# A GRU and an RK4 oscillator: weights by gate, first state ahead of the first point, GRU's second step in the first integration step

### Which function is being tuned?

```python
# layer 1: GRU over x, with a residual
r = sigmoid(x_t @ W_ir + b + h @ W_hr + b)
z = sigmoid(x_t @ W_iz + b + h @ W_hz + b)
n = tanh(x_t @ W_in + b + r * (h @ W_hn + b))
h = (1 - z) * n + z * h
x_t = x_t + h
# layer 2: FitzHugh-Nagumo oscillator, RK4 with DT = 0.01, driven by x_t, with a residual
dq = q - q**3 / 3 - p + x_t + tanh(q) @ coupling.T + bias
dp = EPSILON * (q + ALPHA - BETA * p)
q, p = clip(rk4(q, p, dq, dp))       # four evaluations, one after the other
out_t = x_t + q
```

### What does the change do?

The loads of `wih` and `whh`, one for each half of the input features before, become seven in the order update gate, reset gate, candidate; each piece is rounded and split when it lands. The gates of step 0 follow this order. The load of `x` from time step 4 on waits until the coupling matrix has landed. The state of GRU step 0 is computed, and rounded, ahead of the first point, and its first products stand ahead of that point's coupling. In integration step 1 the whole of GRU step 1 is done, with its state's products behind the last point. Step 2 has its own order. The candidate of steps 3 and later is written to PSUM (`n_ps`, in the bank of `ps_q_even`).

```diff
@@ sync
+                sp.dma_start(wih[:, k, Z], wih_in[:, k, Z]).then_inc(ld_ih_z[k], 16)
+            sp.dma_start(whh[:, :, Z], whh_in[:, :, Z]).then_inc(ld_hh_z, 16)
...
+            sp.dma_start(whh[:, :, N], whh_in[:, :, N]).then_inc(ld_hh_n, 16)
+            sp.dma_start(wih[:, :, N], wih_in[:, :, N]).then_inc(ld_ih_n, 16)
             sp.dma_start(coup[:, :, :], coup_in).then_inc(ld_coup, 16)
...
+            sp.wait_ge(ld_coup, 16)
             sp.dma_start(x[:, 4 * W :], x_in[:, 4:, :].rearrange("p t w -> p (t w)")).then_inc(ld_x, 16)
@@ tensor, before the first step
+            pe.wait_ge(g0_tz, 1)
+            x_part(ps_z, z_cols, 1)
             pe.wait_ge(g0_tr, 1)
             x_part(ps_r, r_cols, 1)
-            pe.wait_ge(g0_tz, 1)
-            x_part(ps_z, z_cols, 1)
             pe.wait_ge(g0_npre, 1)
             x_part(ps_i, n_cols, 1)
             bias_of_h(ps_h)
+            pe.wait_ge(g0_h1, 1)
+            h_part(ps_r, r_cols, (1,))
+            h_part(ps_h, n_cols, (1,))
@@ tensor, body
                     if first:
                         if s == 1:
-                            reset_and_candidate_of_h(g0_h1, g0_h2, 1)
+                            pe.wait_ge(g0_h2, 1)
+                            h_part(ps_r, r_cols, (2,)).then_inc(g1_r, 1)
+                            h_part(ps_h, n_cols, (2,)).then_inc(rh_ready, 1)
                             update_of_h()
                         if s == 2:
                             reset_of_x(i)
-                            update_of_x(i)
+                            candidate_of_x(i)
                         if s == 3:
-                            candidate_of_x(i)
+                            reset_and_candidate_of_h(i)
                     elif i == LATE:
                         if s == 0:
-                            reset_and_candidate_of_h(h1_ready, h2_ready, i - 1)
+                            update_of_x(i - 1)
+                            update_of_h()
                         if s == 1:
-                            update_of_h()
                             reset_of_x(i)
+                            candidate_of_x(i)
                         if s == 2:
-                            candidate_of_x(i)
+                            reset_and_candidate_of_h(i)
+                        if s == 3:
                             update_of_x(i)
-                        if s == 3:
-                            reset_and_candidate_of_h(h1_ready, h2_ready, i)
                             update_of_h()
@@ scalar, candidate
-                act.activation(n[:, :], npre[:, :], ACT.Tanh, scale=1.0 / WSCALE).then_inc(n_ready, 1)
+                act.activation(n_of(i), npre[:, :], ACT.Tanh, scale=1.0 / WSCALE).then_inc(n_ready, 1)
@@ vector, head (rests of the pieces, in the order of the loads)
+                low(wih2[:, k, Z], wih[:, k, Z], wih1[:, k, Z], hi_ih_z, k + 1, lo_ih_z)
...
+            low(wih2[:, :, N], wih[:, :, N], wih1[:, :, N], hi_ih_n, 1, lo_ih_n)
...
+            low(cp2[:, 1, :], coup[:, 1, :], cp1[:, 1, :], hi_coup, 2, lo_coup)
...
             stt(nzb[:, :], z[:, :], 1.0, n[:, :], ALU.subtract, ALU.mult).then_inc(g0_nzb, 1)
+            dve.wait_ge(g0_xbzh, 1)
+            stt(point_x[:, :], xbzh[:, :], STEP[0] / WSCALE, point_c[:, :], op1=ALU.subtract).then_inc(point_x_ready, 1)
             dve.wait_ge(g0_nzb, 1)
-            stt(q1, nzb[:, :], -STEP[0], point3[:, :]).then_inc(q_ready[1], 1)
             dve.tensor_tensor(h_of(0), zh[:, :], nzb[:, :], ALU.subtract).then_inc(g0_h, 1)
+            dve.wait_ge(point_x_ready, 1)
+            stt(point_n[:, :], nzb[:, :], -STEP[0], point_x[:, :]).then_inc(point_n_ready, 1)
+            dve.tensor_tensor(seed1_x[:, :], xbzh[:, :], seed1_p[:, :], ALU.add).then_inc(seed1_x_ready, 1)
+            dve.wait_ge(c_ready[0], 1)
+            dve.wait_ge(point_n_ready, 1)
+            stt(q1, ps_first[:, 0:W], STEP[0] / WSCALE, point_n[:, :]).then_inc(q_ready[1], 1)
@@ vector, body, first step: point 3 and end
+                if first:
+                    new_share(i)
...
                 if first:
-                    recovery(2, i, q2, pacc[1][:, :], pacc_ready[1], pacc[2][:, :], pacc_ready[2])
+                    state(i)
+                    third_recovery(i)
...
                 tanh_rest(3, i)
+                if first:
+                    add_drive(i)
```

More of the change, by code:

```diff
@@ L112, in build @@
         q1, q2, q3 = ps_q_odd[:, 0:W], ps_q_even[:, 0:W], ps_q_odd[:, 0:W]
-        sq_first, praw = ps_q_even[:, W : 2 * W], ps_q_even[:, 2 * W : 3 * W]
+        sq_first, praw, n_ps = (ps_q_even[:, k * W : (k + 1) * W] for k in (1, 2, 3))
         ld_small, ld_x1, ld_x, ld_coup = sem("ld_small"), sem("ld_x1"), sem("ld_x"), sem("ld_coup")
-        ld_wih, ld_whh = [sem(f"ld_wih{k}") for k in range(2)], [sem(f"ld_whh{k}") for k in range(2)]
+        ld_ih_z, ld_hh_z, ld_ih_r = [sem(f"ld_ih_z{k}") for k in range(2)], sem("ld_hh_z"), sem("ld_ih_r")
@@ L118, in build @@
+        ld_hh_r, ld_hh_n, ld_ih_n = sem("ld_hh_r"), sem("ld_hh_n"), sem("ld_ih_n")
         ones, picked, tables = sem("ones"), sem("picked"), sem("tables")
[L119 to L123, removed]
+        hi_x0, hi_coup, hi_b, hi_h = (sem(k) for k in ("hi_x0", "hi_coup", "hi_b", "hi_h"))
@@ new lines, in build @@
+        lo_x0, lo_coup, lo_b, lo_h = (sem(k) for k in ("lo_x0", "lo_coup", "lo_b", "lo_h"))
+        hi_ih_z, hi_hh_z, hi_ih_r, hi_hh_r, hi_hh_n, hi_ih_n = (
+            sem("hi_" + k) for k in ("ih_z", "hh_z", "ih_r", "hh_r", "hh_n", "ih_n"))
+        lo_ih_z, lo_hh_z, lo_ih_r, lo_hh_r, lo_hh_n, lo_ih_n = (
+            sem("lo_" + k) for k in ("ih_z", "hh_z", "ih_r", "hh_r", "hh_n", "ih_n"))
+        g0_r, g0_tr, g0_hn, g0_in, g0_z, g0_tz, g0_zs, g0_rh, g0_npre, g0_n, g0_zh, g1_r = (
+            sem(k) for k in ("g0_r", "g0_tr", "g0_hn", "g0_in", "g0_z", "g0_tz", "g0_zs", "g0_rh", "g0_npre", "g0_n", "g0_zh", "g1_r"))
@@ L148, in build @@
         H = N3 // 3
-        whh_pieces = [(0, slice(0, 2 * H)), (0, slice(2 * H, N3)), (1, slice(0, H)), (1, slice(2 * H, N3)), (1, slice(H, 2 * H))]
+        R, Z, N = (slice(g * H, (g + 1) * H) for g in range(3))
         def x_pair(c, part):
@@ L165, in build, with n_of @@
         LATE = 2
+        def n_of(i):
+            return n[:, :] if i <= LATE else n_ps
         def steps(body):
@@ L205, in _ @@
             pool.wait_ge(picked, 4)
+            pool.wait_ge(lo_coup, 1)
             for s in (2, 3):
@@ L245, in half_outputs, with output @@
                 pool.tensor_tensor(two(outb, c), xc, two(hist_h, c), ALU.add).then_inc(y_ready, 1)
-            def body(i, last_gru=False, last=False):
-                first = i == 1
-                if i == LATE:
[L250 to L259, removed]
+            def output(t):
+                pool.wait_ge(y_ready, t // 2 + 1)
+                pool.tensor_tensor(outb[:, at(t)], outb[:, at(t)], hist_q[:, at(t)], ALU.add).then_inc(out_ready, 1)
@@ new lines, in x_low @@
+            def x_low(c):
+                pool.wait_ge(xhi_ready, c)
+                pool.tensor_tensor(x_pair(c, 1), two(x, c).rearrange("p (t w) -> p t w", t=2), x_pair(c, 0),
+                                   ALU.subtract).then_inc(xlo_ready, 1)
+            def body(i, last_gru=False, last=False):
+                if i == 1:
+                    pool.wait_ge(t2_ready[2], i)
+                    kept_share(i)
+                    pool.wait_ge(t2_ready[3], i)
+                    state_rest(i)
+                    return
+                pool.wait_ge(t2_ready[0], i)
+                base_with_drive(2, i)
+                base_with_drive(3, i)
+                base_with_q0(2, i)
+                pool.wait_ge(t2_ready[1], i)
+                if i == LATE:
+                    base_with_q0(3, i)
+                    kept_share(i)
+                else:
+                    if not last:
@@ L272, in body @@
+                if i == LATE:
+                    half_outputs(0)
+                if not (last_gru or last):
+                    state_rest(i)
+                if i != LATE:
+                    output(i - 2)
                 if last:
@@ L275, in body @@
                 pool.wait_ge(t2_ready[3], i)
[L276 to L280, removed]
-                    half_outputs((i - 1) // 2)
[L282 to L286, removed]
+                if i % 2 == 1:
+                    half_outputs((i - 1) // 2)
+                elif i // 2 + 1 < T // 2:
+                    x_low(i // 2 + 1)
+                if i == LATE:
+                    output(0)
             steps(body)
@@ L312, in x_products, with x_of_first @@
                         last = mm(ps, half, wih1, k, tile, xk[1], False)
+                return last
+            def x_of_first(ps, first_tile, part):
+                for half in range(HALVES):
+                    tile = first_tile + half
+                    for k in range(2):
+                        xk = [xhl[:, bass.ds(p * W + k * B, B)] for p in range(2)]
```

(182 more changed lines are left out.)

90 lines of the change are left out of this document (35 added, 55 removed).

### Where does the old version spend its time?

How to read it: one execution, slowest core, us unless ns; L and a number is a source line. 1 busy time by engine, 2 the same in 40 slices (tenths; PEclk the granted TensorE clock), 3 DMA queues, 4 the chain that set the end, 5 groups by cost and what they waited for, 6 DMA issues and landing times.

```text
span 163.0 us, 10691 instructions
## 1 busy us (share of the span) xinstructions
PE 135.2 (83%) x4098; PEld 123.6 (76%) x4098; DVE 151.6 (93%) x944; ACT 113.5 (70%) x635; POOL 82.7 (51%) x262
## 2 busy tenths in 40 slices
PE   0168698999898999999989998998899999998642
PEld 0158688888888888888888888887888888898431
DVE  0799899999999999999999999999999999999973
ACT  3794677677776767677776867676777767676650
POOL 5042465655555555655556454555455555555440
PEclk9999959755955865675595576598585567559555
DMA  4940000000000000000010000000000000000000
GB/s 147 414 172 4 8 4 20 6 6 20 4 22 6 16 4 20 6 6 20 6 22 4 16 4 22 4 6 20 8 20 4 18 4 20 6 6 20 4 18 16
DMA packets 5570, 4.70 MB, mean 29 GB/s; under 512 B 4496, under 2 KB 4752, under 8 KB 5520
## 3 DMA queue, kind: packets, MB, share of 16 engines
q1 hardware_dynamic: 5376, 3.87, 7.5%
q10 hardware_dynamic: 144, 0.16, 0.3%
HBM read 2.98 MB, written 1.05 MB: 25 GB/s over the span
## 4 chain that ended last, share of the span: by engine, by line
PE 48%; DVE 24%; ACT 18%; issue 6%; DMA 3%; DVEq 0%
PE ps_c_first L295 21%; ACT t L471 10%; PE ps_c_other L295 10%; DVE ps_q_odd L623 7%; PE ps_i L295 5%; DVE ps_q_even L623 5%; ACT sp L461 5%; PE ps_z L295 5%; PE ps_r L295 4%; DVE p L815 3%; DMA small<-small_dram 3%; DVE cub L623 3%; ACT sq L474 2%; DVE whh L623 1%; DVE wih L623 1%
## 5 line engine op out<-in xcount | busy, mean ns | idle before, releaser
L295 PE MATMUL ps_c_first<-t,cp 128*128 128x32 bf16 (+1 forms) x768 | 34.6, 187 | 12.2 <-ACT t L471 9.8
L295 PEld LDWEIGHTS ps_c_first<-t,cp 128*128 128x128 f16 x768 | 28.0, 103 | 18.2 <-ACT t L471 14.6
L295 PE MATMUL ps_c_other<-t,cp 128*128 128x32 bf16 (+1 forms) x768 | 34.6, 187 | 4.3 <-ACT t L471 2.6
L295 PEld LDWEIGHTS ps_c_other<-t,cp 128*128 128x128 f16 x768 | 28.0, 103 | 9.3 <-ACT t L471 5.6
L627 DVE TENSOR_TENSOR t<-t 128x64 f16<-128x64 f32 x128 | 29.0, 227 | 2.3 <-ACT t L471 0.9
L227 POOL TENSOR_TENSOR base_d<-sp,drive 128x64 f32<-128x64 f32 x62 | 18.6, 322 | 22.1 <-DVE t L627 22.1
L471 ACT ACTIVATE t<-ps_q_odd 128x64 f32<-128x64 f32 x64 | 14.3, 224 | 15.6 <-DVE ps_q_odd L623 13.7
L461 ACT ACTIVATE sp<-p 128x64 f32<-128x64 f32 x64 | 15.7, 247 | 10.1 <-DVE p L815 10.0
L295 PE MATMUL ps_r<-xhl,wih 128*128 128x32 f16 x384 | 15.2, 183 | 8.1 <-DVE wih L623 8.1
L295 PE MATMUL ps_r<-h,whh 128*128 128x32 f16 x384 | 20.5, 186 | 0.5 <-DVE whh L623 0.3
L232 POOL TENSOR_TENSOR base_q<-sq,base_d 128x64 f32<-128x64 f32 x62 | 20.0, 322 | 1.6 <-ACT sq L461 0.9
(11 more groups left out here) (102 smaller groups left out, 405.9 us busy)
## 6 DMA issues: line engine op xcount, KB each, us to landing
out_dram<-outb SPq DMA_DIRECT2D x15, 64.0 KB, 1.6
x<-x_dram SPq DMA_DIRECT2D x1, 896.0 KB, 7.1
wih<-wih_dram SPq DMA_DIRECT2D x2, 384.0 KB, 4.2
whh<-whh_dram SPq DMA_DIRECT2D x2, 384.0 KB, 5.3
coup<-coup_dram SPq DMA_DIRECT2D x1, 256.0 KB, 5.9
small<-small_dram ACTq DMA_DIRECT2D x1, 161.0 KB, 4.1
x<-x_dram SPq DMA_DIRECT2D x1, 64.0 KB, 5.4
out_dram<-outb SPq DMA_DIRECT2D x2, 32.0 KB, 1.5
```

The costliest lines, as they stand in the source:

```text
L295: return pe.matmul(ps[:, half * B : (half + 1) * B], w[:, k, tile * P : (tile + 1) * P], mov, start=start, stop=True, skip_group_check=True)
```

### How fast was the old version?

| | before |
|---|---|
| median of 3 runs | 165.25 us (164.99 to 165.28) |
| profiled execution: its time, its span | 164.72 us, 163.0 us |
| mean granted TensorE clock | 0.688 of full |
| VectorE busy | 151.6 us, 93% |
| TensorE busy | 135.2 us, 83% |
| ScalarE busy | 113.5 us, 70% |
| GpSimd busy | 82.7 us, 51% |
| chain that ended last | TensorE 48%, VectorE 24%, ScalarE 18%, issue 6%, DMA 3% |

### What did the forecast say?

The prediction took the serial recurrence to bind the kernel: time of the first integration point plus 32 step lengths. Gains of 1.3 - 0.1 + 0.9 + 0.1 = 2.2 us off 165.25 gave 163.0 us, range 161.8 to 164.2.

### What happened to the run time?

The kernel now needs 1.1% less time.

| | before | changed |
|---|---|---|
| median | 165.12 us (4 runs, 164.82 to 165.28) | 163.20 us (4 runs, 163.01 to 163.41) |
| ratio to before | | 0.9886, 95% interval 0.9866 to 0.9906 |
| profiled execution: span | 163.0 us | 161.5 us |
| mean granted TensorE clock | 0.688 | 0.678 |
| first point written at | 13.34 us | 13.60 us |

A forecast was written before the change was run, and what follows sets the result against it.

The forecast's parts named there:

- Steps 2 and 3: Excess of 1.49 us over step 4, from the GRU's second step and state products; 0.9 us counted as saved.
- The head: Up to the first point: splitting by gates from 4.95 us moves it from 13.34 to about 12.05, gaining 1.3 us.
- The way to the other side: Candidate weights land some 2 us late, TensorE's load eats the gain in steps 1 to 3: about 165.8; slower, 0.04.
- TensorE's load ahead of step 1: At the first point TensorE is still busy with next inputs and half the state product, giving back some 0.1 us.
- The late steps: Steady steps: reading the candidate from PSUM may shorten its 0.30 us product on VectorE; 0.1 us in all.
- Holding back the late inputs: Loads: frees bandwidth only for weights that mostly landed in time; 0.

### Why the time was right and its parts were not

The prediction gave 163.0 us, and 163.2 was measured. The kernel became 1.92 us faster. The main cause is the new order of the GRU's work around steps 1 to 3, together with the state formed and multiplied ahead of the first point: with the candidate left in SBUF, everything else in the change took the kernel from 165.17 to 164.13 us (ratio 0.9926). Steps 2 and 3 fell from 5.59 and 5.00 us to 5.08 and 4.49. The second cause is the candidate in PSUM: done alone on the kernel before, it took the time from 164.82 to 164.41 us.

- **The head was to give 1.3 us and lost 0.26: this step failed.** It added 4.5 us of splits, 2.0 of small operations and 0.6 for the last matmuls and the candidate from 4.95 us on, as if each weight were there when wanted. VectorE started at 4.16 and split at 4.44 us in place of 6.46, but then idled 1.45 us until the third load, landed at 6.3 us, was rounded. The small operations were mis-sized too: counting each operation until the next one starts, splits took 4.8 us and small operations 3.2, against 3.1 in the kernel before, so the 2.0 came from no row. The candidate of step 0 started at 12.00 us, as it had at 11.99, and the first point moved from 13.34 to 13.60 us: between the two, three operations on tiles in SBUF ran beside GpSimd's work and took 0.34, 0.36 and 0.46 us, where such operations took 0.22 to 0.23 before. The way to the other side that the prediction named, candidate weights that land late, occurred in another form: the third load came late. When the same program, but for the candidate's place in later steps, ran with that load 0.26 us later, its first point came 0.27 later. Longer runs in the loads (2 KB for 1 KB) brought the third load 0.3 us forward and the fourth back, left the first point at 13.61 us, and gave 0.9883 of before, against 0.9886. The Trainium skill, "DMA: Bandwidth & Descriptors", Specifications, puts the least transfer for full rate at 512 B. The trace agrees in part: with runs of 1 KB it shows 338 GB/s from 5.1 to 6.4 us, but only 173 from 3.3 to 5.1; what slowed the transfers there stays open.
- **Steps 2 and 3 were to give 0.9 of their 1.49 us excess, and gave 1.02.** The reason given held: the wait for the rounded state and the 36 state matmuls ahead of step 3 are gone; 26 matmuls stand there now, and the rounded state that they need is there long before. The prediction missed that this is tied to the head. With the old head and the new steps, steps 2 and 3 were as short, but step 1 grew to 4.71 us from its first point, against 3.90; that kernel took 164.79 us against 165.17 (ratio 0.9972). In that step the reset gate's state products had to go behind a coupling, which shows as a wait of 0.31 us; another wait, of 0.54 us, is for the most part put to no engine. With the new head and the old steps the kernel took 165.02 against 165.17, with two waits in step 2, 0.34 and 0.57 us, that nothing in the profile explains. So neither half gave more than about 0.4 us, which the candidate in PSUM, that both had, gave alone; but why they gave so little is shown only for the 0.31 us.
- **TensorE's load ahead of step 1 was to cost 0.1 us.** Step 1 grew by 0.19 from its first point to its end, but this load is not shown as the reason: with the same head and the old order of the steps, step 1 took 3.62 us, less than the 3.71 of before. The growth came with the new order inside step 1.
- **The late steps were to give 0.1 us: mis-sized.** They gave 0.9 in the profiles. The prediction read that TensorE had no gap beside a product of 0.30 us, in a stretch where the clock was low; where it was high, 0.82 to 0.85 granted, TensorE was done sooner and the product of 0.30 us held the second point back: the point came 0.61 us after the start of its coupling, and 0.56 with the product at 0.21. Such steps took 4.50 us in place of 4.55. Leaving the long steps aside, the late steps gained 0.40 us; with the place changed alone they gained 0.28 in its profile, and the time 0.41. The 0.40 is the upper end: without the long steps, steps 4 to 32 took 131.56 to 131.76 us in the six profiles with the candidate in PSUM, and 131.82 and 131.96 in the two with it in SBUF; one of the six, that with the late inputs not held back, had no step under 4.51. What PSUM spares the product is shown by the traces, though no run tested it: the product ran beside an operation of GpSimd in every late step, and beside GpSimd VectorE's operation was lengthened only when both its sources lay in SBUF. ScalarE's write went from 0.26 to 0.23 us. The Trainium skill, "ScalarE: Activation LUTs", Step-by-step, says that ScalarE writes PSUM faster than SBUF, with which this agrees.
- **The other 0.5 us of the late steps lies in single long steps**, whose excess over 4.55 us was 0.81 us before and 0.29 after. They seem bound to the arrangement of the program: the step of 4.88 us recurred as 4.89 at the same step when only the candidate's place was changed, and the 24th step took 4.68 to 4.73 us in all six kernels with the new head or the new steps, 4.54 and 4.56 in the other two. Their cause wasn't tested, and no part of the time saved is assigned to them as shown.
- **Holding back the late inputs was to be worth 0.** Without it the kernel took 163.62 us against 164.82, ratio 0.9925, in place of 163.20, ratio 0.9886, so it may be worth 0.4 us by the medians or 0.6 by the ratios; its trace shows 0.07 by the end of step 3. This stays open.

So the total was near by luck, because errors met: in the profiles, which differ by 1.5 us where the times differ by 1.9, the head with step 1 was put 1.65 us too high, the late steps 0.8 and steps 2 and 3 0.1 too low.

### What carries over to other kernels?

When a start-up is bound by conversions of loaded data, lay the landing time of each piece beside the time at which its conversion would start; a sum of the converting engine's work alone assumes that nothing arrives late. Size the small operations from the rows as well: here they took 3.2 us where 2.0 had been put down. In a serial recurrence, moving work out of one step is worth what the waits at that step's boundary show, but try such a move with what has to come before it, since either half alone may show little, as both did here. Where the clock alternates, look for the operation that binds in the stretches at the upper level as well; an operation hidden at the lower level can still be worth shortening. Look also at what GpSimd does beside a VectorE operation that takes longer than its like.

### What did the runs show of the hardware?

- A scalar_tensor_tensor on 128x64 float32 took 0.20 to 0.24 us, and up to 0.50 when both sources lay in SBUF and GpSimd was at work beside it. In the eight traces, none of the 4,494 with a source in PSUM took over 0.233 us, though 3,836 of them overlapped a GpSimd operation. Of those with both sources in SBUF, none of the 429 without such an overlap took over 0.235 us, and 208 of the 701 with one took over 0.24. The product with the candidate is one of these: 0.30 us from SBUF in the late steps, 0.21 from PSUM. No run moved GpSimd's work away, so the cause is read from the traces and not tested, and why the other overlapping ones stayed short is open.
- In these kernels engines made single waits that the profile puts to no other engine. The kernel with the new head and the old steps has one of 0.34 us in VectorE and one of 0.57 us in TensorE. Steps over 4.62 us, whose cause is open, added 0.3 to 1.3 us to steps 4 to 32 in each profile, as much as most parts of this change.
- The issue of a 256 KB load in runs of 1 KB held SyncE's queue for 0.61 us, and of 2 KB for 0.43 us. The mean rate of the transfers from 3.3 to 5.1 us was 173 GB/s with runs of 1 KB, 220 with runs of 2 KB and 404 in the kernel before with runs of 3 KB; yet doubling the runs didn't bring the first point forward.
